# A two-layer gated attention kernel on eight cores: 30 identity products of TensorE taken out, a new order of all steps, and closing waits moved to the reader

### What does this kernel compute?

```python
x = x + tanh(g_xattn[0]) * L0_xattn(layernorm(x), ctx_1024, Wq, bq, Wk, bk, Wv, bv)
x = x + tanh(g_ffn[0])   * L0_ffn(layernorm(x), w1, b1, w2, b2)
x = x + tanh(g_xattn[1]) * L1_xattn(layernorm(x), ctx_1024, ctx_1024)
x = x + tanh(g_ffn[1])   * L1_ffn(layernorm(x), gate_w, lb_bias, w1, w2, cfc, cproj)

# L0_xattn: a query scaled by ten logistic steps s = 3.9*s*(1-s) of its norm, projections Q, K, V,
#   FFT over the sequence, Hamilton (quaternion) products Q*K*V in the spectrum, inverse FFT
# L0_ffn:   h = bitlinear(x, w1, b1); h = gelu(h); bitlinear(h, w2, b2)
#   bitlinear: rmsnorm, activations rounded to int8 steps, weights to -1, 0, 1
# L1_xattn: causal softmax attention, 16 heads of 16, queries x, keys and values ctx_1024
# L1_ffn:   logits = x @ gate_w.T; the 2 best of 8 experts; each expert square(relu(x @ w1)) @ w2,
#   and a shared expert that all tokens use
```

### What does the change do?

The 15 `spin` steps go, and `ORDER` is written anew. The steps of an item keep their order within a stage, but stand elsewhere between the steps of other stages and items. In the first item `wsum` (the sum of weight magnitudes) now precedes `nyquist` on TensorE, the key-value step comes in three parts between the projections, and the statistics and `sig` of item 1 come earlier. In item 1 `proj_kv` goes ahead of `int1_T` and `ffn1_0`; before it stood between `ffn1_0` and `ffn1_1`. Experts of an item are interleaved with other steps at a finer grain.

A link is split into `mark` (the instruction signals) and `settle` (the engine waits for the signal). The last instruction of a step is only marked, and the step that reads its result settles: so in the Hamilton pieces, the logistic steps, the key-value parts, the gates and a few constants. The order (core of the text; the rest is of the same kind) and the code:

```diff
@@ -78,188 +78,213 @@
 
 
 ORDER = """
-w1 spin65
-a0 stats
-w1 spin50
 p0 ident
-a0 sig
-w1 spin19
-a0 keys ctx
+a0 stats sig keys ctx
 p0 small
 a0 proj_kv logistic0 logistic1 logistic2 query
-k0 kv_mat kv_re kv_im
-a0 dft proj_q
+k0 kv_mat
+a0 dft
 p0 sums
+k0 kv_re
+a0 proj_q
+k0 kv_im
 f0 q_mat
+p0 wsum
 a0 nyquist
-f0 ham0 ham1
-p0 wsum
-f0 ham2 ham3 spectrum inverse
-p0 round0 round1 clip0 clip1 ternary0
-a1 stats keys
+f0 ham0
+a1 stats
+f0 ham1
+p0 round0 round1
+a1 keys
+f0 ham2 ham3 spectrum
+p0 clip0
+a1 ctx
+f0 inverse
+a1 sig
+p0 clip1 ternary0
 f0 x1 centre
 p0 ternary1
-w1 spin89
 f0 int1
-a1 ctx
-f0 int1_T
-a1 sig
-w1 spin44 spin64
-f0 ffn1_0 gelu0
-a1 proj_kv logistic0
-f0 amax0 ffn1_1 gelu1
-a1 logistic1 logistic2
+a1 proj_kv
+f0 int1_T ffn1_0
+a1 logistic0
+f0 gelu0 amax0 ffn1_1 gelu1
+a1 logistic1
 k1 kv_mat
+a1 logistic2 query
 f0 amax1 int2_cols int2
-a1 query
-k1 kv_re kv_im
+k1 kv_re
 f0 int2_T ffn2
+b0 qstats qpad
 a1 dft
-b0 qstats qpad
+b0 query_T0 query_T1
+k1 kv_im
+b0 max0 max1 max2
 a1 proj_q
-f1 q_mat ham0
-b0 query_T0 query_T1
-w1 spin16
-b0 max0 max1 max2
-f1 ham1
+b0 max3 shift0
+f1 q_mat
+b0 max4 exp0 max5 exp1 exp2 shift1
 a1 nyquist
-w1 spin59
-b0 max3 shift0 max4 exp0 max5 exp1 exp2
-w1 spin66
-b0 shift1
-w1 spin55 spin12
-b0 exp3 mix0 exp4 exp5
-f1 ham2 ham3 spectrum inverse
+f1 ham0 ham1
+b0 exp3 mix0 exp4
+f1 ham2 ham3
+b0 exp5
+f1 spectrum inverse
+a2 keys
+f1 x1 centre
 b0 mix1
-w1 spin2 spin42
-f1 x1
-w1 spin31
-f1 centre
-a2 keys
+a2 ctx
 f1 int1
 b0 heads
-a2 ctx
 f1 int1_T ffn1_0 gelu0
-w1 spin4
 b0 y
 a2 proj_kv
-f1 amax0 ffn1_1
+f1 amax0
 b0 moe
+f1 ffn1_1
+k2 kv_mat
...
 e2 down8
+e3 up0
 b3 logits
-e3 up0 up1 rank down0 gates up2 down1 up3 down2 up4 down3 up5 down4 up6 down5 up7 down6 up8 down7 down8
+e3 up1 rank gates down0 up2 down1 up3 down2 up4 down3 up5 down4 up6 down5 up7 down6 up8 down7 down8
 """
 SCHEDULE = [(line[0], int(line.split()[0][1:]), step) for line in ORDER.split("\n") if line for step in line.split()[1:]]
 
@@ -525,11 +550,16 @@
         def logistic(eng, link, g, r):
 
             n = STAT_GROUPS[g]
-            for _ in range(4 * r, min(4 * r + 4, LOGISTIC_STEPS)):
+            if r:
+                link.settle()
+            for series in range(4 * r, min(4 * r + 4, LOGISTIC_STEPS)):
+                if series > 4 * r:
+                    link.settle()
                 eng.tensor_scalar(OMS[:, n], SIG[:, n], -1.0, 1.0, ALU.mult, ALU.add)
                 link(eng.tensor_scalar(RS[:, n], SIG[:, n], LOGISTIC_R, None, ALU.mult))
-                link(eng.tensor_tensor(SIG[:, n], RS[:, n], OMS[:, n], ALU.mult))
+                link.mark(eng.tensor_tensor(SIG[:, n], RS[:, n], OMS[:, n], ALU.mult))
             if r == 2:
+                link.settle()
                 link(eng.tensor_scalar(MOD[:, n], SIG[:, n], 0.1, 1.0 - 0.05, ALU.mult, ALU.add))
                 eng.wait_ge(s_transform_in, 32)
                 link(eng.tensor_tensor(MOD[:, n], MOD[:, n], per_batch(wave_sb[:, :], g), ALU.mult))
@@ -575,10 +605,11 @@
             if name == "kv_mat":
                 A.wait_drained(eng, it, ("proj_kv", 0))
                 A.wait_drained(eng, it, ("proj_kv", 1))
-                link(quaternion_matrices(eng, mat_kv, raw_kv))
+                quaternion_matrices(eng, mat_kv, raw_kv).then_inc(steps, 1)
                 return
             part = 0 if name == "kv_re" else 1
             link.k = 1 if part == 0 else 4
+            eng.wait_ge(steps, 6 * it + link.k)
             products(eng, prod_kv[:, 0], key[:, 0], value[:, part])
             link(products(eng, prod_kv[:, 1], key[:, 1], value[:, 1 - part]))
             link(eng.tensor_tensor(prod_kv[:, 0], prod_kv[:, 0], prod_kv[:, 1], ALU.subtract if part == 0 else ALU.add))
@@ -589,10 +620,7 @@
             eng.tensor_tensor(o[:, 1:4:2], k0[:, 1:3], k1[:, 0:4:3], ALU.add)
             eng.tensor_tensor(o[:, 0], k0[:, 0], k1[:, 1], ALU.subtract)
             last = eng.tensor_tensor(o[:, 2], k1[:, 2], k0[:, 3], ALU.subtract)
-            if part == 0:
-                link(last)
-            else:
-                last.then_inc(s_kv, 1)
+            last.then_inc(steps if part == 0 else s_kv, 1)
 
         block = stack.enter_context(nc.Block())
 
@@ -945,7 +973,8 @@
                     for n in range(2):
                         nc.scalar.activation(unread, ternary_in[:, 2048 * n:2048 * (n + 1)], ACT.Abs,
                                              accum_out=wsum[:, n:n + 1]).then_inc(s_sums, 1)
-                        act.wait_ge(s_sums, n + 1)
+                        if n == 0:
+                            act.wait_ge(s_sums, 1)
                 elif name.startswith("round"):
                     n = int(name[5])
                     act.wait_ge(s_scaled, 1)
@@ -1121,10 +1150,18 @@
 
                     self.base, self.k = it * self.n, k
 
-                def __call__(self, ins):
+                def mark(self, ins):
+
                     self.k += 1
                     ins.then_inc(self.s, 1)
+
+                def settle(self):
+
                     pool.wait_ge(self.s, self.base + self.k)
+
+                def __call__(self, ins):
+                    self.mark(ins)
+                    self.settle()
 
             link_s = Chain(s_pool_stats, 2)
             link_a, link_f, link_b, link_l = (Chain(s_pool_a, counts["pool_a"]), Chain(s_pool_f, counts["pool_f"]),
@@ -1245,7 +1282,7 @@
                 dve.wait_ge(s_const, 16 * N_CONST)
                 dve.wait_ge(s_prep_act, 1)
                 v.tensor_copy(mask_sb[:], mask_in)
-                step(v.tensor_scalar(bias_sb[:], bias_sb[:], float(S), None, ALU.mult), 1)
+                v.tensor_scalar(bias_sb[:], bias_sb[:], float(S), None, ALU.mult).then_inc(s_prep_steps, 1)
 
             def step(ins, n):
                 ins.then_inc(s_prep_steps, 1)
@@ -1312,18 +1357,21 @@
                     for kind, l_part, r_part in ((0, 0, 0), (1, 1, 1)) if piece == 0 else ((2, 0, 1), (3, 1, 0)):
                         last = products(v, prod[:, kind], mat_q[:, l_part], key_value[:, r_part])
                     if piece == 1:
-                        link_f(last)
+                        link_f.mark(last)
                 elif piece == 2:
+                    link_f.settle()
                     v.tensor_tensor(prod[:, 0], prod[:, 0], prod[:, 1], ALU.subtract)
-                    link_f(v.tensor_tensor(prod[:, 2], prod[:, 2], prod[:, 3], ALU.add))
+                    link_f.mark(v.tensor_tensor(prod[:, 2], prod[:, 2], prod[:, 3], ALU.add))
                 else:
+                    link_f.settle()
                     k0, k1 = prod[:, 0:4:2, 0], prod[:, 0:4:2, 1]
                     v.tensor_tensor(mat_q[:, :, 1:4:2], k0[:, :, 1:3], k1[:, :, 0:4:3], ALU.add)
                     v.tensor_tensor(mat_q[:, :, 0], k0[:, :, 0], k1[:, :, 1], ALU.subtract)
-                    link_f(v.tensor_tensor(mat_q[:, :, 2], k1[:, :, 2], k0[:, :, 3], ALU.subtract))
+                    link_f.mark(v.tensor_tensor(mat_q[:, :, 2], k1[:, :, 2], k0[:, :, 3], ALU.subtract))
 
             def spectrum():
 
+                link_f.settle()
                 v.tensor_tensor(spec_out[:, :, 0:4:2], mat_q[:, :, 0:2], mat_q[:, :, 2:4], ALU.add)
                 v.tensor_tensor(spec_out[:, 0, 1:4:2], mat_q[:, 1, 0:2], mat_q[:, 1, 2:4], ALU.subtract)
                 v.tensor_tensor(spec_out[:, 1, 1:4:2], mat_q[:, 0, 2:4], mat_q[:, 0, 0:2],
@@ -1380,6 +1428,8 @@
 
                         dve.wait_ge(s_kv, it)
                     A.wait_full(dve, it, ("proj_kv", 0))
+                    if first(it):
+                        dve.wait_ge(s_prep_steps, 1)
                     v.tensor_tensor(raw_kv[:, 0].rearrange("p v c n -> p (v c n)"), A.bank(it, ("proj_kv", 0))[:, :],
                                     bias_sb[:, 1:3, :].rearrange("p v d -> p (v d)"), ALU.add
                                     ).then_inc(A.s_drained["dve"], 1)
@@ -1393,9 +1443,10 @@
                     A.wait_drained(dve, it, ("proj_q", 0))
                     A.wait_drained(dve, it, ("proj_q", 1))
                     quaternion_matrices(v, mat_q, raw_q).then_inc(s_matrices, 1)
-                    dve.wait_ge(s_matrices, it + 1)
-                    dve.wait_ge(s_kv, it + 1)
                 elif name.startswith("ham"):
+                    if name == "ham0":
+                        dve.wait_ge(s_matrices, it + 1)
+                        dve.wait_ge(s_kv, it + 1)
                     hamilton(int(name[3]))
                 elif name == "spectrum":
                     spectrum()
@@ -1404,8 +1455,8 @@
                     drained(Fr, v.scalar_tensor_tensor(x_all[:, it], Fr.bank(it, ("inverse", 0))[:, :]
                                                        .rearrange("p (t d) -> p t d", t=TILES), tgain[:, 0:1],
                                                        x_all[:, it], ALU.mult, ALU.add))
+                elif name == "centre":
```

(166 more changed lines are left out.)

### What does the profiler show before the change?

One profiled execution on the slowest core, in us unless ns is written; L12 is line 12 of the kernel. 1 busy time (PEld: TensorE's weight loads), 2 busy tenths in 40 slices (PEclk: granted clock), 3 DMA queues, 4 the chain that ended last, 5 costly groups with the idle time before them and its releaser, 6 DMA issues.

```text
span 337.6 us, 5229 instructions; the slowest of 8 cores (322.2 to 337.6 us)
## 1 busy us (share of the span) xinstructions
PE 293.3 (87%) x1840; PEld 214.6 (64%) x1840; DVE 216.4 (64%) x575; ACT 184.2 (55%) x278; POOL 85.5 (25%) x260
## 2 busy tenths in 40 slices
PE   0970885678989999999898899989999999999995
PEld 0540452653445688866666586667789767888884
DVE  1289757869656878585645997975785782274222
ACT  2337486534837782526594685464776747524331
POOL 5705737114621101123220201354011003210000
PEclk9985577588888888888889999999999999999999
DMA  6999840000020000000003000000000000000000
GB/s 172 288 319 342 204 60 0 0 1 3 2 24 7 0 2 1 3 0 2 0 2 31 31 3 1 2 0 2 0 0 34 2 0 2 0 2 32 2 0 31
DMA packets 22475, 13.55 MB, mean 40 GB/s; under 512 B 17777, under 2 KB 21297, under 8 KB 21938
## 3 DMA queue, kind: packets, MB, share of 16 engines
q1 hardware_dynamic: 22450, 13.23, 14.8%
HBM read 12.18 MB, written 1.05 MB: 39 GB/s over the span
## 4 chain that ended last, share of the span: by engine, by line
PE 69%; DVE 9%; POOL 8%; ACT 6%; issue 4%; DMA 1%; SPq 1%; POOLq 0%; DVEq 0%; ACTq 0%
PE ps L921 18%; PE ps L930 18%; PE ps L729 4%; DVE q_pad L1485 3%; PE ps L761 3%; PE ps L752 3%; PE ps L711 3%; PE ps L817 3%; PE ps L856 3%; PE ps L863 2%; PE ps L796 2%; PE ps L786 2%; PE ps L821 2%; PE ps L844 2%; POOL st_a L531 1%
## 5 line engine op out<-in xcount | busy, mean ns | idle before, releaser
L921 PE MATMUL ps<-y_t,moe_sb 128*128 128x256 f32 x288 | 71.7, 396 | 0.7 <-issue 0.7
L930 PE MATMUL ps<-moe_sb,relu_sb 128*128 128x256 f32 x288 | 71.2, 393 | 0.0
L921 PEld LDWEIGHTS ps<-y_t,moe_sb 128*128 128x128 f32 x288 | 55.9, 198 | 9.1 <-issue 1.2
L930 PEld LDWEIGHTS ps<-moe_sb,relu_sb 128*128 128x128 f32 x288 | 55.6, 197 | 9.1 <-issue 1.1
L1560 DVE SCALAR_TENSOR_TENSOR x_all<-ps,gate,x_all 128x256 f32<-128x256 f32 x64 | 28.0, 479 | 33.9 <-PE ps L930 33.7
L1096 ACT ACTIVATE relu_sb<-ps 128x512 f32<-128x512 f32 x36 | 21.5, 596 | 45.1 <-PE ps L921 45.1
L1217 POOL TENSOR_SCALAR_AFFINE_SELECT probs<-probs 128x256 f32<-128x256 f32 (+1 forms) x48 | 23.6, 506 | 45.5 <-ACT probs L962 43.8
L1485 DVE TENSOR_REDUCE q_pad<-ps 128x2 f16<-128x512 f32 (+1 forms) x48 | 29.8, 690 | 3.4 <-PE ps L711 3.3
L962 ACT ACTIVATE probs<-ps 128x512 f32<-128x512 f32 x48 | 24.8, 607 | 1.8 <-PE ps L711 1.8
L962 ACT ACTIVATE q_t<-ps 128x1024 f16<-128x1024 f16 x16 | 16.1, 1026 | 15.4 <-PE ps L752 15.4
L1098 ACT ACTIVATE relu_sb<-relu_sb 128x512 f32<-128x512 f32 x36 | 22.7, 632 | 1.1
(11 more groups left out here) (186 smaller groups left out, 505.9 us busy)
## 6 DMA issues: line engine op xcount, KB each, us to landing
moe_sb<-in_moe_t SPq DMA_DIRECT2D x2, 2304.0 KB, 17.4
probs<-in_w_t SPq DMA_DIRECT2D x2, 1024.0 KB, 9.8
x_all<-in_x SPq DMA_DIRECT2D x4, 256.0 KB, 12.5
ctx_all<-in_ctx_in SPq DMA_DIRECT2D x4, 256.0 KB, 6.2
v_all<-in_ctx_in SPq DMA_DIRECT2D x8, 128.0 KB, 5.0
out_x<-x_all SPq DMA_DIRECT2D x4, 256.0 KB, 2.2
wkv_sb<-in_wkv_t SPq DMA_DIRECT2D x1, 512.0 KB
b_sb<-in_b SPq DMA_DIRECT2D x1, 512.0 KB, 8.0
```

What stands on the lines that cost most here:

```text
L921: last = mm(up_ps[:, m * S:(m + 1) * S], moe1_sb[:, c, at + m * 128:at + (m + 1) * 128], y_t[:, c, u % BUFS, :], start=c == 0, stop=c == 1)
L930: last = mm(down_ps[:, t * 256:(t + 1) * 256], relu_sb[:, g % HIDDEN_BUFFERS, m, t * 128:(t + 1) * 128], moe2_sb[:, m, at:at + 256], start ...
```

### How fast was the old version?

| what | value |
|---|---|
| time, median of 3 runs | 327.58 us (326.73 to 363.65) |
| span of the profiled core (core 5, the slowest) | 337.6 us |
| spans of the eight cores in that execution | 322.2 to 337.6 us |
| median of die 0 / die 1 in it | 325.6 us / 332.0 us |
| PE busy on core 5 | 293.3 us (87%) |
| DVE / ACT / POOL busy on core 5 | 216.4 / 184.2 / 85.5 us |
| share of the chain that ended last: PE / DVE / POOL / ACT | 69% / 9% / 8% / 6% |

### Faster or slower?

The edit cost 3.0% of the run time.

The changed kernel took 337.28 us (median of 4 runs, 335.71 to 337.63) against 327.6 us before: a ratio of 1.0299, 95% interval 1.0259 to 1.0338. It is 9.7 us slower.

What follows compares the result with a forecast made beforehand. It took a chain through all engines to bound the first 110 us and TensorE the rest. Sum: 327.6 - 2 - 1 - 2 - 1 + 1 + 1.5 = 324.1 us; predicted 324.0 us, range 317.0 to 332.0 us.

Steps and rivals of the forecast that it cites:

- From 110 us on TensorE bounds the kernel, and the new order wins 2 us of its idle time: From about 110 us to the end: TensorE bounds; of some 11 us idle time left, 2 us are won.
- Taking the 30 identity products out gives 1 us: First 110 us: the products take about 11 us but most fill gaps; removing them gains 1 us.
- The logistic series earlier and the projection out from between the feed-forward products give 2 us: Gap of 7.86 us before the second transposes: earlier logistic series and key-value projection moved out gain 2 us.
- Moved waits give 1 us: Waits moved to their readers gain 1 us.
- The sum of weights ahead of the Nyquist transposes costs 1 us: Nyquist transposes, whose result ended the first inverse's wait at 36.48 us, come behind the sum of weights: 1 us later.
- These four together, a gain of 3 us: First 110 us: products out 1, logistic and projection 2, moved waits 1, less 1 for the sum of weights.
- More stretches at a clock of 0.50 cost 1.5 us: With less work on TensorE, more stretches fall to a granted clock of 0.50, costing 1.5 us.
- The strongest way to the other side: 75 to 110 us: half of TensorE's 29 us of work at the lower clock loses 10 us, about 334 us.

### Why was the prediction wrong?

**The main cause.** The new order moves the query projection, the matrices and the Hamilton products of item 1 on VectorE behind the row maxima of item 0, and the second half of the key-value products into their place. The sum of the prediction had no term for this move. With that group of steps put back, and nothing else, the kernel took 330.65 us instead of 337.28: 6.6 of the 9.7 us lost. The group costs in two ways, both in the stretch from the query transposes to the expert transposes of item 0, which took 39.4 us instead of 34.3. First, VectorE's spectrum ends 20.0 us after the query transposes instead of 15.6 (15.4 to 16.7 with the group put back), and TensorE waits for it. Second, TensorE, after a thin stretch (busy for 2.74 of 4 us from 92 to 96 us) and a wait of 1.2 us, does the inverse transform and the products behind it, up to about 108 us, at a granted clock of 0.50 (1.2 GHz): 2.04 us a part of the inverse instead of 1.13.

The cores of one execution of the changed kernel show the second way by itself: seven took 39.4 to 39.6 us for that stretch, but core 2, whose spectrum was as late (20.0 us) and whose inverse ran at the full level of 2.4 GHz, took 35.3 us and ended at 329.9 us, against 332.8 to 335.0 for the others. So 4.1 us hang on the clock behind the spectrum. The remaining 1.0 us of the 5.1 is a balance: the spectrum is 4.5 us later, and from its end to the expert transposes core 2 needed 15.3 us instead of the 18.7 of before, 3.4 less. How much of the 4.5 us is itself due to the clock of 0.77 between 75 and 90 us, instead of 1.00, is open; with the products put back into the new order and a clock of 0.89 there, the spectrum ended after 18.9 to 19.0 us.

**The second cause** was not in the prediction at all. The copy of the identity now stands ahead of the first statistics. Each engine takes its instructions in the order of the program, so VectorE waited for the identity's transfer until 7.92 us, though the tokens land by about 3.6 us; the statistics started at 8.21 us instead of 3.59. With the statistics alone put first again the kernel took 333.25 us instead of 337.28. The page "TensorE: Matmul & The Clock Gate" of the Trainium skill, section "Architectural detail: the array is 16× 32×32, not 1× 128×128", calls the queues of ScalarE and VectorE strict FIFO; the trace agrees, with those 4.6 us.

The two repairs do not simply add: singly they bring 6.6 and 4.0 us, and the run with the statistics first and the whole middle in the old order brought 8.1 of the 9.7 us (329.2 us). The two alone, together, were not run.

The steps of the prediction, one by one:

- *From 110 us on TensorE bounds the kernel, and the new order wins 2 us of its idle time.* The first half holds: it is busy for 30.00 of 30.00 us between 230 and 260 us in both. The second failed. From the expert transposes of item 0 to the end it takes 217.7 us instead of 216.4, so 1.3 us are lost there. It took 217.7 us too with the Hamilton products early, but 216.0 to 216.3 with the whole middle in the old order and the new order behind it: the new order behind 110 us wins next to nothing, and the loss hangs on another step that moved in the middle. Which one stays open.
- *Taking the 30 identity products out gives 1 us.* It costs. With none of them issued in the old order, the median span of a core rose from 324.0 to 327.1 us, and the time was 331.1 us. Most of them did fill gaps, as was said, but they also kept the clock at 1.00 from 75 to 110 us; without them it was 0.64 to 0.89 from 75 to 90 us. The price depends on the order around them: the new order with its Hamilton products early has no such products and is at 330.65 us.
- *The logistic series earlier and the projection out from between the feed-forward products give 2 us.* Nearly right in size, right in half of the mechanism: from the first to the second transposes of item 0 it is 13.2 us (65.50 - 52.30) instead of 14.6 (62.48 - 47.89), 1.4 us less. That came from the projection, which no longer stands between them. The gap before the second transposes, which the prediction named, did not shrink: 8.45 us instead of 7.86.
- *Moved waits give 1 us.* In the old order they give nothing that shows: with the old order and the moved waits the median span of a core was 323.8 us against 324.0. By the text of the kernel most readers there stand directly behind their writer, so that the same wait is met one step later. Their effect in the new order was not measured.
- *The sum of weights ahead of the Nyquist transposes costs 1 us.* It does not show. With the statistics first and the middle in the old order, and this step where the change puts it, the first transposes of the feed-forward layer started at 48.00 us, as before (47.89).
- *These four together, a gain of 3 us.* The head as a whole was forecast near enough, once the late statistics are taken away: with the statistics first the query transposes started at 71.2 to 72.6 us, before at 73.1 to 75.6, so some 2 to 3 us are won there.
- *More stretches at a clock of 0.50 cost 1.5 us.* The right mechanism, at about a third of its size: 4.1 us on seven of eight cores in one stretch alone. It was no plain increase either: item 0's inverse transform, at the lower level before (6.3 us from its start to the next work), ran at the full level in the changed kernel (3.3 us).

So the step that failed is the middle of the kernel, from 75 to 110 us. The prediction gave it 1.5 us of low clock and nothing for VectorE, and did not follow, one by one, the steps whose place changes what VectorE does between 75 and 90 us, where it was busy for 14.83 of 15 us before. The runs showed 5.1 us lost there, 4.1 of them by the clock. The strongest way to the other side was the clock between 75 and 110 us, with about 334 us. It named the right place and the right sign. That its time came within 3.3 us of the measured one is luck: it put 10 us on the clock, where 4.1 were measured, and kept all the gains, of which only those of the head came, while the late statistics were missing.

The same page of the Trainium skill, section "Part 1: The HAM clock gate", says that the array's clock stands at the lower level by default and that activity releases it, and that the same kernel changes level at another point from run to run. The first agrees with the stretch at 0.50 that follows the thin one; near the second comes that core 2 ran the inverse at the full level with the same program and in the same execution as the others. Why the products, put back into the new order, held the clock on six cores and not on two, was not settled.

### What carries over to other kernels?

- When the order of steps is made anew, follow each engine through the stretch in which it was nearly full before. Here VectorE's filler work (Hamilton products in the gaps of the row maxima) was moved behind, and the price came twice, in VectorE's own chain and in TensorE's clock: 6.6 us from one group of steps.
- The first instruction of an in-order engine that waits for a transfer should be the one whose data lands first; one swapped pair of steps was worth 3.3 us by the spans and 4.0 us by the times, of 337.
- Products that nobody reads can hold up the clock of TensorE (about 3 us here), but they are not the only means: with the Hamilton products early and no such products, the stretch from the query transposes to the expert transposes of item 0 took 32.4 to 33.8 us, against 34.3 us before with them.

### What did the runs show of the hardware that was not expected?

- The cost of a low clock depends on where it falls. With the Hamilton products early, two cores had a granted clock of 0.66 from 75 to 90 us and the other six 0.87 to 1.00. The spectrum ended 16.7 us after the query transposes on the two and 15.4 to 15.8 on the six, so there the low clock went with about 1.3 us. At 98 to 108 us of the changed kernel, where the chain of waits runs on TensorE itself, it cost 4.1 us: each part of the inverse took 2.04 instead of 1.13 us.
- Within one execution of the changed kernel the cores fell into two groups with nothing between them: 35.3 us or 39.4 to 39.6 us for the same stretch of the same program, and 35.4 to 35.6 or 39.9 with the products put back. The metric takes the slowest core, so a help that works on six cores of eight moves it little.
- One copy of VectorE, the keys' second part, took 1.98 us at 99.56 us in the changed kernel, where GpSimd was busy for 4.46 us of the 6 from 98 to 104, and 0.69 us in the kernel with the early products, at 99.04 us, where GpSimd stood idle. That the two engines held each other up is only argued; no run here isolates it. On core 2, the fast one, the copy was as slow (1.94 us), so it is not what made the others long.
